# Two products of zeros in an unused bank ahead of attention units

## The edit

Ahead of an attention unit, and so ahead of its wait, `keep` issues two bf16 products of zeros, 64 rows deep and 512 columns wide, into 32 rows of bank 4. It does so in ticks 14, 15, 19 to 22 and 26 to 53, once for each active chain: 62 units, 124 products. Its own wait is for the last reader of bank 4 ahead of it. Nothing reads what it writes.

```diff
+        KEEP = {14: (s_x, 8 * NN), 15: (s_x, 8 * NN)}
+        KEEP |= {t: (s_sgx, NP) for t in range(19, 23)}
+        KEEP |= {t: (s_py, 2 * NP - 1) for t in range(26, TB[0] + 1)}
 
         def tick(t):
             items = []
             for ch in range(2):
                 q, r = divmod(t - 6 * ch, NT2)
                 if 0 <= q < NP:
+                    if t in KEEP:
+                        items.append(("keep", t))
                     items.append(("max" if r < 6 else "exp", ch, q, r))
...
+            def keep(t):
+
+                e.wait_ge(*KEEP[t])
+                for _ in range(2):
+                    e.matmul(bank[4][96:128, :], identb[64:128, 0:32], idle[64:128, :], start=True, stop=True)
+
...
             def item(kind, *a):
                 if kind in ("max", "exp"):
                     unit(*a)
+                elif kind == "keep":
+                    keep(*a)
```

## The program it belongs to

```python
x = x + L0_attn(layernorm(x))      # gated delta rule with short convolutions, 16 heads
x = x + L0_ffn(layernorm(x))       # one product with sign(weight)
# L1 attention, on layernorm(x)
q = (x @ wq.T).reshape(b, s, NKV, GS, HD)
k = (x @ wk.T).reshape(b, s, NKV, HD)
v = (x @ wv.T).reshape(b, s, NKV, HD)
att = jnp.einsum('bsgmd,btgd->bgmst', q, k) / scale
att = jnp.where(causal, -jnp.inf, att)
att = jax.nn.softmax(att, axis=-1)
ctx = jnp.einsum('bgmst,btgd->bsgmd', att, v).reshape(b, s, DIM)
x = x + ctx @ wo.T
x = x + L1_moe(layernorm(x))       # top 2 of 8 experts
```

## Baseline

| | before |
|---|---|
| time, median of 3 (lowest to highest) | 1277.22 us (1275.9 to 1280.51) |
| the profiled execution: time, span | 1273.57 us, 1271.8 us |
| PE (TensorE), DVE, ACT, POOL busy | 86%, 72%, 63%, 47% of the span |
| mean granted TensorE clock, whole span | 0.924 |
| granted clock, 900 to 920, 920 to 940, 940 to 960 us | 0.52, 0.99, 0.76 |
| granted clock, 960 to 980, 980 to 1,000, 1,000 to 1,020 us | 0.93, 0.84, 0.76 |
| granted clock, 1,020 to 1,040, 1,040 to 1,060, 1,060 to 1,100 us | 0.70, 0.66, 0.74 |
| granted clock, 1,100 to 1,140 us | 1.00 |

### Profiler output for the unedited kernel

One profiled execution on the slowest core, in us unless ns is written; L12 is line 12 of the kernel. 1 busy time (PEld: TensorE's weight loads), 2 busy tenths in 40 slices (PEclk: granted clock), 3 DMA queues, 4 the chain that ended last, 5 costly groups with the idle time before them and its releaser, 6 DMA issues. The chain is left out here.

```text
span 1271.8 us, 35409 instructions
## 1 busy us (share of the span) xinstructions
PE 1097.6 (86%) x13760; PEld 776.7 (61%) x13760; DVE 914.8 (72%) x1850; ACT 803.6 (63%) x1483; POOL 598.2 (47%) x1216
## 2 busy tenths in 40 slices
PE   5768899999999999999989889996878777798991
PEld 1113576776676776677677677674534333697990
DVE  5865789998899998899977877884467676352232
ACT  4756888888988888998866757752333433332330
POOL 2334466667567667567656665554010105004304
PEclk9878999999999999999989989998697866898996
DMA  7012222222222222222213221312010103488982
GB/s 247 1 43 69 55 71 53 55 73 53 53 72 54 53 58 69 51 61 61 59 44 89 58 70 51 72 34 28 8 25 11 29 7 118 141 289 275 328 299 55
DMA packets 131655, 106.23 MB, mean 84 GB/s; under 512 B 60112, under 2 KB 119376, under 8 KB 131232
## 3 DMA queue, kind: packets, MB, share of 16 engines
q1 hardware_dynamic: 129440, 99.76, 27.9%
q0 software_dynamic: 2048, 4.20, 1.0%
HBM read 84.06 MB, written 15.73 MB: 78 GB/s over the span
## 5 line engine op out<-in xcount | busy, mean ns | idle before, releaser
L1965 POOL TENSOR_TENSOR SU<-SU 128x14 f32<-128x14 f32 (+6 forms) x448 | 155.1, 346 | 34.9
L1969 POOL TENSOR_TENSOR SU<-SU 128x14 f32<-128x14 f32 (+6 forms) x448 | 154.9, 346 | 35.1
L1505 DVE SCALAR_TENSOR_TENSOR vc<-vy,conv,vc 128x512 f32<-128x512 f32 x192 | 151.4, 789 | 13.9 <-ACT vc L1192 13.5
L1505 DVE SCALAR_TENSOR_TENSOR kc<-ky,conv,kc 128x512 f32<-128x512 f32 x162 | 126.7, 807 | 10.9 <-ACT kc L1166 10.0
L2051 POOL TENSOR_TENSOR RR<-RR,nh 128x8 f32<-128x8 f32 x32 | 65.1, 2036 | 133.8 <-DVE RR L1647 133.7
L1851 DVE TENSOR_TENSOR vy<-bank,vc 128x512 f32<-128x512 f32 x46 | 31.8, 692 | 100.3 <-PE bank L1050 94.7
L733 PE MATMUL pair<-SM,KQ 64*128 64x128 f32 (+1 forms) x512 | 74.9, 370 | 17.2 <-DVE AM L1575 13.5
L1941 POOL TENSOR_TENSOR st<-st,nh 128x4 f32<-128x4 f32 x16 | 19.0, 1186 | 125.3 <-DVE st L1481 116.7
L697 PE MATMUL pair<-xnT,WQ 128*128 128x512 f32 x128 | 74.4, 664 | 0.2 <-DVE SM L1524 0.2
L665 PE MATMUL pair<-xnT,WQ 128*128 128x512 f32 x128 | 72.5, 652 | 1.5 <-ACT xnT L1154 0.8
L1808 DVE TENSOR_REDUCE SM<-pair 128x4 f32<-128x1024 f32 x32 | 39.1, 1223 | 46.8 <-PE pair L965 46.7
(11 more groups left out here) (314 smaller groups left out, 3163.2 us busy)
## 6 DMA issues: line engine op xcount, KB each, us to landing
AM<-in_wex_dram SPq DMA_DIRECT2D x32, 768.0 KB, 6.1
SM<-dscr SPq DMA_DIRECT2D x58, 256.0 KB, 3.8
V<-in_wex_dram SPq DMA_DIRECT2D x14, 768.0 KB, 5.4
et<-dscr SPq DMA_DIRECT2D x38, 256.0 KB, 3.8
SM<-fscr SPq DMA_DIRECT2D x64, 128.0 KB, 3.0
scratch<-AM SPq DMA_DIRECT2D x128, 48.0 KB, 1.8
SU<-scratch SPq DMA_DIRECT2D x256, 15.5 KB
xs<-idle SPq DMA_DIRECT2D x2, 1472.0 KB, 9.2
```

The source lines that it names most:

```text
L1505: e.scalar_tensor_tensor(c, y[:, :, k:k + 256], conv[:, ct, k:k + 1], c, ALU.mult, ALU.add).then_inc(s_c, 1)
L1965: e.tensor_tensor(tmp[:, 0:k, 0:15 - k], sub[:, 0:k, k:k + 1].to_broadcast([128, k, 15 - k]), sub[:, k:k + 1, k + 1:16].to_broadcast([128, ...
L1969: e.tensor_tensor(sub[:, 0:k, k + 1:16], sub[:, 0:k, k + 1:16], tmp[:, 0:k, 0:15 - k], ALU.subtract).then_inc(s_su, 1)
```

## Measured

The edit cost 2.5% of the run time.

The changed kernel took 1307.58 us (median of 10 runs, 1302.96 to 1311.52) against 1276.17 us for the kernel before in 10 runs. The ratio is 1.025 with a 95% interval of 1.0225 to 1.0274: 31 us slower. The profiled execution spans 1301.6 us, against 1271.8 us, so the two traces differ by 29.8 us.

A forecast was written before the change was run, and what follows sets the result against it. TensorE and DVE were taken to share the path in the ticks from about 916 to 1,095 us. 22 us saved less 13 to 17 us added gave 5 to 9 us off, taken as 8: 1,269 us, range 1,253 to 1,286.

The forecast's parts named there:

- Where the path is: Ticks from about 916 to 1,095 us: TensorE and DVE share the path; DVE and ACT wait for TensorE's scores.
- The clock still falls in the long gap: TensorE's 4 to 5 us waits behind DVE's normalisation: stay over 4 us behind a 0.43 us pair, clock still falls.
- TensorE is busier afterwards and should regain 2.4 GHz sooner: After the long gaps: 78 us at 1.2 GHz shrink by two thirds, 22 us saved, nearly all on the path.
- The cost of the pairs: Ahead of 62 unit waits: 27 to 35 us of streaming, half hidden in waits, 13 to 17 us on the path.
- The other side that was named: Gaps lower the clock as long, nothing returns: 17 us added, 1,294 us at worst; slower by over 0.5%: chance 0.24.

## Afterwards

### Why the prediction was wrong

The prediction was 1,269 us, 8 us faster, in a range of 1,253 to 1,286 us; measured were 1307.6 us. The main cause of the outcome: the pairs hold TensorE for 42 us in a stretch where it paces the other engines; only 13 us of idle time took them up; and products over 64 rows of the array did not bring TensorE's clock back any sooner, so nothing was returned. With the waits alone, without the products, the kernel took 1275.4 us; with the same number of products of the same width over all 128 rows and 32 columns of the array it took 1286.3 us; over 64 rows and 32 columns 1307.6 us.

- **Where the path is: right.** It was said that TensorE and DVE share the path in the second layer's attention ticks. The whole difference of the two traces, 29.8 us, lies between the turn of maxima just ahead of the first pair and the first expert product (145.5 us before, 175.5 after), and DVE and ACT do the same work there.
- **The clock still falls in the long gap: right, but the gap did not stay over 4 us.** TensorE's longest wait for a maximum behind DVE's normalisation was 4.9 us before and is 3.6 us after the change, and the clock fell even behind one of 1.7 us. With pairs of zeros over all 128 rows and columns it also fell in or behind each wait of 2.8 to 4.0 us, and came back sooner: its low stretches lasted 3 to 7 us, against 7 to 24 us with the change.
- **"TensorE is busier afterwards and should regain 2.4 GHz sooner", by two thirds of the low time: this is the step that failed.** It stood in the sum with 22 us saved, and nothing was saved. In the stretch the time at 1.2 GHz rose from 66.8 to 80.4 us. From 1,064 to 1,084 us TensorE was busy without a gap at 1.2 GHz, pairs of zeros between the units' products. The prediction took busy time for what the clock answers to. The runs show that it depends on which products are added: pairs over 128 rows cut the time at 1.2 GHz to 24 to 28 us, with zeros as with data and with 32 columns of the array as with 128; pairs over 64 rows left it at 72 to 80 us, with zeros as with data. The Trainium skill, in "TensorE: Matmul & The Clock Gate", Part 1, "What's actually happening", says that the clock gate is set by how busy the engine has been of late. By that rule the clock should have been back well before the end of the 20 us of solid busy time; the trace doesn't agree with these shallow pairs in between, and it does with pairs over 128 rows, where the clock was up again within 5 us of the gap.
- **The cost of the pairs: too small, in what they hold and in what is hidden.** 27 to 35 us of streaming were forecast, and by the same count 36 us came (40 pairs of 0.43 us, 22 of 0.86). But a pair holds TensorE for 0.53 us at the upper level and 0.96 us at the lower until the next product starts, 42.3 us in the stretch. Half was to vanish in waits, which left 13 to 17 us on the path. TensorE's idle time fell by 13.1 us, under a third of the 42.3, and 29 us stayed. The pair is a fixed length ahead of each unit, and more than half of the idle time before (20.6 of 37.0 us) lies in five gaps of 3.3 to 4.9 us, of which a pair takes only a part.
- **The kernel's own products: no part of the loss.** They hold TensorE for 109.3 us in the stretch, against 108.6 us before. So 42.3 us of pairs, 0.7 us of own products and 13.1 us hidden give the 29.9 us of the stretch. The 24 us of low clock around the 20 us above were 14 us at the same place before; that the pairs delay the products which would bring the clock back is argued from the two timelines and not shown by a run of its own.
- **The other side that was named** (the gaps pull the clock down as long as now, the pairs cost their time and nothing returns) was the right mechanism at a size too small: 17 us on the path were given and 30 us came.
- **Had the clock come back as forecast, it would still not have paid.** With pairs of zeros over the whole array the time at 1.2 GHz did shrink by about two thirds, from 67 to 24 us, and the kernel took 1286.5 us against 1276.9, ratio 1.0098. In its trace the pairs hold TensorE for 34.9 us of the stretch, and its own products take 87.9 us for 108.6: 20.7 us returned, close to the 22 us forecast. Idle time took up 9.1 us. 34.9 less 20.7 less 9.1 is 5 us slower in that trace. So the return came about as forecast once the pairs had 128 rows, and the forecast of a faster kernel still failed by the price of the pairs, 26 us on the path where 13 to 17 were given.

### What to carry to other kernels

Filling products are paid at full price wherever the unit behind them would have started at once. Take that price from the start of such a group to the start of the next one, not from the columns alone. Filling only ahead of the units that really wait long is the next thing to try; no run here shows what that gives. Before counting on a clock that comes back, look in a trace for a stretch with that same shape of product in it, and see at which level it ran; here 128 rows brought the clock back sooner and 64 did not. A control with the waits alone, and one with the same products in another shape, tell the price from the return in a single comparison.

### What the runs showed of the hardware that had not been expected

- TensorE can be busy without a gap for 20 us and stay at 1.2 GHz (granted clock 0.50 from 1,064 to 1,084 us). In that time 5.8 us went to the pairs over 64 rows, 3.5 us to products over 48 and 51 rows, and 10.8 us to products over 128 rows.
- Between 64 by 32 and 128 by 32 the same pairs of 512 columns moved the time at 1.2 GHz in the stretch from 80.4 to 28.0 us; going on to 128 by 128 changed little (24.0 us), and mask values in place of zeros changed little in either shape (71.5 and 27.8 us).
- The rows and columns of the array that a product uses hardly change its time at a given level: pairs of 512 columns took 0.60 and 1.03 us with 64 rows by 32 columns, and 0.59 and 1.06 us with 128 by 128.
- A pair holds TensorE longer than its columns: 0.43 us of columns at the upper level and 0.86 us at the lower became 0.53 and 0.96 us from its start to the start of the next product.
